# Queries, keys and values of an attention block: splitting 192 channels as 128 + 64 instead of 96 + 96

## The chip, the cores and the metric

The kernel runs on one core of one Trainium2 chip. The metric is the time of one execution in device microseconds (us). In the names of the profile, PE is TensorE's matrix unit, PEld its loading of the stationary operand (the weights), DVE is VectorE, ACT is ScalarE, POOL is GpSimd and SP is SyncE, which issues most of the DMAs; SPq is SP's queue.

## What is computed

The reference tokenizes 64 images (a regular and a deformable convolution, 196 tokens of 192 channels each), appends 32 text tokens, and runs one attention block and one quantized feed-forward block. The part that the change touches is the start of the attention block:

```python
h = _L0_tok_ref(x, ...)                      # (64, 196, 192)
h = jnp.concatenate([h, txt], axis=1)        # (64, 228, 192)
xn = _layernorm(h, axis=-1)
qkv = xn @ qkv_w.T + qkv_b                   # 192 channels -> 3 x 192
q, k, v = ...                                # 12 heads of 16 channels
qgr = jnp.linalg.qr(q, mode='reduced')[0]    # the kernel takes this from q'q (gram) and its factor
kgr = jnp.linalg.qr(k, mode='reduced')[0]
```

All of it is in 32-bit floats.

## The kernel before

The kernel is a row of stages, each with its own buffers and a block of engine programs: `tokenize`, `resample` (skipped at run time here), `qkv`, `factor`, `attend`, `ffn`. A stage starts when the one before it is over. The change is in `qkv` alone.

`qkv` works on one image per tick: 228 tokens, in two token tiles of 128 and 100 (`tiles = ((0, T0), (1, T1))`). Semaphores written out by hand order the engines, and `staged` runs the steps of one engine in a fixed order, each with a lag in images: `staged(pe, B, (2, project_qk), (1, turn_normed), (2, project_v), (3, turn))` means that in tick t TensorE projects queries and keys of image t-2, transposes the normalized tokens of image t-1, projects the values of image t-2, and makes the gram matrices and transposes of image t-3.

A projection contracts over the 192 channels. They stand on the rows (partitions) of the array as two chunks of `C` = 96 channels; chunk 0 has a 97th row of ones, against which the weights `w` hold the bias. For each token tile there are two matmuls that add up in PSUM, chunk 0 and chunk 1, with 97 and 96 rows. The stationary operand is the transposed tokens (`normed_t`, 128 or 100 columns), the moving one the weights (384 columns for queries and keys, 192 for values). Each of these matmuls of 32-bit floats shows as two records in the trace, each with its weight load; a transpose shows as one.

- `turn_normed` (L650): four transposes into `norm_ps`, of 96 channels each. `copy_normed` (L708, ScalarE) copies the result into `normed_t`.
- `project_qk` (L660): four matmuls into `qk_ps[0]` and `qk_ps[1]`, two PSUM banks. ScalarE copies the first out (`copy_qk`, L716), VectorE the second (L760).
- `project_v` (L668): four matmuls into one bank, `v_ps`; VectorE copies them out (L764).
- `turn` (L683, L690): 24 matmuls of 32 columns for the gram matrices, at three column positions of the array, and eight transposes.

SyncE loads each image in three DMAs and stores its results in five. Elsewhere in the program the lines that the prediction borrows from are L1238 in `attend`, whose matmuls use 16 rows at a time at different row positions of the array, and write all of 120 columns; and L1461, where VectorE adds a PSUM tile and one in SBUF.

Of the kernel before, what the change touches and what calls it, by code (L numbers as in the profile page):

```python
# [21 lines left out]
ALU = mybir.AluOpType  # L22
# [3 lines left out]
B = 64  # L26
# [5 lines left out]
N = NP + NT  # L32
D = 192
# [513 lines left out]
def qkv(nc, io, tokens, scratch):  # L547

    img = tokens.rearrange("g p (u d) -> (g p u) d", u=2).rearrange("(b n) d -> b n d", n=NP)
    with ExitStack() as ctx:  # L550
        def sb(name, shape, dt=F32):
            return ctx.enter_context(nc.sbuf_tensor("b_" + name, shape, dt))
# [7 lines left out]
        def two(make, name, *a):  # L560
            return [make(f"{name}{b}", *a) for b in range(2)]

        w = sb("w", [C + 1, 2, 3 * D])
        ident = sb("ident", [128, 128])
        eps = sb("eps", [128, 1])
        h = two(sb, "h", [128, 2, D])
# [2 lines left out]
        std = two(sb, "std", [128, 2])  # L569
        rstd = sb("rstd", [128, 2])  # L570
        normed = two(sb, "normed", [128, 2, D])
        normed_t = two(sb, "normed_t", [C + 1, 2, N])
        qk = two(sb, "qk", [128, 2, 2 * D])
        v = two(sb, "v", [128, 2, D])
        gram = two(sb, "gram", [C, 4, QUAD])
# [1 line left out]

        norm_ps = ps("norm_ps", [128, 512])
        qk_ps = two(ps, "qk_ps", [128, 512])
        v_ps = ps("v_ps", [128, 512])  # L580
        gram_ps = ps("gram_ps", [128, 512])
        turn_ps = ps("turn_ps", [128, 2, 512])

        w_in, setup, dve_step, fence = sem("w_in"), sem("setup"), sem("dve_step"), sem("fence")
        h_in, moments_done, std_done, normed_done, turned = (two(sem, n) for n in (
            "h_in", "moments_done", "std_done", "normed_done", "turned"))
        normed_t_done = sem("normed_t_done")
# [4 lines left out]
            "top_stored", "v_stored", "gram_stored", "qk_t_stored"))  # L592
        block = ctx.enter_context(nc.Block())
        tiles = ((0, T0), (1, T1))

        @block.sync
        def _(sp):
            sp.dma_start(w[0:C], io["qkv_w"][0:C]).then_inc(w_in, 16)
            sp.dma_start(w[C:C + 1], io["qkv_w"][C:C + 1]).then_inc(w_in, 16)
            sp.dma_start(ident[:], io["ident"]).then_inc(w_in, 16)  # L600

            def load(i, b):
                g = 2 * i + b
                sp.wait_ge(normed_done[b], i)
                sp.dma_start(h[b][:, 0, :], img[g, 0:T0]).then_inc(h_in[b], 16)
                sp.dma_start(h[b][0:NP - T0, 1, :], img[g, T0:NP]).then_inc(h_in[b], 16)
                sp.dma_start(h[b][NP - T0:T1, 1, :], io["txt"][g]).then_inc(h_in[b], 16)

            def store_v(i, b):
                g = 2 * i + b  # L610
                for t in range(2):
                    sp.wait_ge(qk_out[t], g + 1)
                sp.dma_start(scratch["top"][g], qk[b][0:HD, 0, :]).then_inc(top_stored[b], 16)
                sp.wait_ge(v_out[b], 2 * (i + 1))
                sp.dma_start(scratch["v"][g, 0:T0], v[b][:, 0]).then_inc(v_stored[b], 16)
                sp.dma_start(scratch["v"][g, T0:N], v[b][0:T1, 1]).then_inc(v_stored[b], 16)

            def store_turned(i, b):
                g = 2 * i + b
                sp.wait_ge(gram_out[b], i + 1)  # L620
                sp.dma_start(scratch["gram"][g], gram[b][:]).then_inc(gram_stored[b], 16)
                sp.wait_ge(qk_t_out[b], i + 1)
                sp.dma_start(scratch["qk_t"][g], qk_t[b][:]).then_inc(qk_t_stored[b], 16)

            staged(sp, B, (0, load), (3, store_v), (4, store_turned))
            for b in range(2):
                sp.wait_ge(top_stored[b], 16 * B // 2)
                sp.wait_ge(v_stored[b], 32 * B // 2)
                sp.wait_ge(gram_stored[b], 16 * B // 2)
                sp.wait_ge(qk_t_stored[b], 16 * B // 2)  # L630

        @block.gpsimd
        def _(pool):
            nc.gpsimd.memset(eps[:], EPS).then_inc(setup, 1)
            for b in range(2):
                nc.gpsimd.memset(normed_t[b][:], 1.0).then_inc(setup, 1)
                nc.gpsimd.memset(moments[b][:], 1.0).then_inc(setup, 1)

        @block.tensor
        def _(pe):  # L640
            pe.wait_ge(w_in, 48)
            pe.wait_ge(setup, 5)

            def turn_normed(i, b):
                g = 2 * i + b
                pe.wait_ge(normed_done[b], i + 1)
                pe.wait_ge(normed_t_done, g)
                for t, rows in tiles:
                    for c in range(2):
                        last = nc.tensor.transpose(norm_ps[0:C, N * c + T0 * t:N * c + T0 * t + rows],  # L650
                                                   normed[b][0:rows, t, C * c:C * c + C], ident[0:rows, 0:rows])
                last.then_inc(turned[b], 1)

            def project_qk(i, b):
                g = 2 * i + b
                pe.wait_ge(normed_t_done, g + 1)
                for t, rows in tiles:
                    pe.wait_ge(qk_out[t], g)
                    for c in range(2):
                        last = nc.tensor.matmul(qk_ps[t][0:rows, 0:2 * D], normed_t[b][0:C + 1 - c, c, T0 * t:T0 * t + rows],  # L660
                                                w[0:C + 1 - c, c, 0:2 * D], start=c == 0, stop=c == 1)
                    last.then_inc(qk_done[t], 1)

            def project_v(i, b):
                pe.wait_ge(v_out[1 - b], 2 * (i + b))
                for t, rows in tiles:
                    for c in range(2):
                        last = nc.tensor.matmul(v_ps[0:rows, D * t:D * t + D], normed_t[b][0:C + 1 - c, c, T0 * t:T0 * t + rows],  # L668
                                                w[0:C + 1 - c, c, 2 * D:3 * D], start=c == 0, stop=c == 1)
                last.then_inc(v_used[b], 1)  # L670

            def turn(i, b):
                g = 2 * i + b
                for t in range(2):
                    pe.wait_ge(qk_out[t], g + 1)
                pe.wait_ge(gram_out[1 - b], i + b)

                for r in range(4):
                    for t, rows in tiles:
                        for group in range(C // QUAD):  # L680
                            at = QUAD * group
                            part = qk[b][0:rows, t, C * r + at:C * r + at + QUAD]
                            last = nc.tensor.matmul(gram_ps[at:at + QUAD, QUAD * r:QUAD * r + QUAD], part, part,  # L683
                                                    start=t == 0, stop=t == 1)
                last.then_inc(gram_done, 1)
                pe.wait_ge(qk_t_out[1 - b], i + b)
                for r in range(4):
                    for t, rows in tiles:
                        at = N * (r % 2) + T0 * t
                        last = nc.tensor.transpose(turn_ps[0:C, r // 2, at:at + rows],  # L690
                                                   qk[b][0:rows, t, C * r:C * r + C], ident[0:rows, 0:rows])
                last.then_inc(qk_used[b], 1)

            staged(pe, B, (2, project_qk), (1, turn_normed), (2, project_v), (3, turn))

        @block.scalar
        def _(act):
            act.wait_ge(setup, 5)

            def norm(i, b):  # L700
                act.wait_ge(moments_done[b], 2 * (i + 1))
# [3 lines left out]
            def copy_normed(i, b):  # L705
                act.wait_ge(turned[b], i + 1)
                act.wait_ge(v_used[b], i)
                nc.scalar.activation(normed_t[b][0:C, :, :], norm_ps[0:C, 0:2 * N].rearrange("p (c n) -> p c n", c=2),  # L708
                                     ACT.Copy).then_inc(normed_t_done, 1)

            def copy_qk(i, b):
                g = 2 * i + b
                act.wait_ge(qk_done[0], g + 1)
                act.wait_ge(qk_used[b], i)
                act.wait_ge(top_stored[b], 16 * i)
                nc.scalar.activation(qk[b][:, 0, :], qk_ps[0][:, 0:2 * D], ACT.Copy).then_inc(qk_out[0], 1)  # L716

            def back(i, b):
                act.wait_ge(qk_used[b], i + 1)
# [1 line left out]
                nc.scalar.activation(qk_t[b][:].rearrange("p (a c) n -> p a (c n)", a=2), turn_ps[0:C, :, 0:2 * N],  # L721
                                     ACT.Copy).then_inc(qk_t_out[b], 1)

            staged(act, B, (0, norm), (2, copy_qk), (1, copy_normed), (3, back))

        @block.vector
        def _(dve):
            dve.wait_ge(setup, 5)

            def statistics(i, b):  # L730
                g = 2 * i + b
# [23 lines left out]

            def copy_qkv(i, b):
                g = 2 * i + b
                dve.wait_ge(qk_done[1], g + 1)
                dve.wait_ge(qk_used[b], i)
                nc.vector.tensor_copy(qk[b][0:T1, 1, :], qk_ps[1][0:T1, 0:2 * D]).then_inc(qk_out[1], 1)  # L760
                dve.wait_ge(v_used[b], i + 1)
                dve.wait_ge(v_stored[b], 32 * i)
                for t, rows in tiles:
                    nc.vector.tensor_copy(v[b][0:rows, t, :], v_ps[0:rows, D * t:D * t + D]).then_inc(v_out[b], 1)  # L764

            def back(i, b):
                g = 2 * i + b
# [1201 lines left out]
```

## Time and profile before

| | |
|---|---|
| time, median of 3 runs | 3063.1 us (3059.57 to 3068.26) |
| profiled execution | 3074.29 us, span 3072.6 us |
| busy | PE 85%, DVE 75%, ACT 63%, POOL 33% |
| `qkv` stage | its first DMA is issued at 621.8 us, its last matmuls run at 1009 us |

The span is the time from the first to the last instruction in the trace. Busy shares are averages over stages with different limits; what a change in one stage is worth is read from that stage's own rows. TensorE's busy time is modelled from the start of a matmul to its estimated end, and matmuls overlap in it, so the starts are what to read.

### The profile page before, as it was taken

How to read it: one execution, taken by the hardware profiler on the slowest of the kernel's cores; microseconds unless marked ns; L12 is line 12 of the kernel's file. 1: busy time of each engine (PE TensorE's matmuls, PEld its weight loads, DVE VectorE, ACT ScalarE, POOL GpSimd, SP SyncE). 2: the span in 40 equal slices, each digit the busy share in tenths (PEclk: the TensorE clock that was granted, in tenths of full speed). 3: DMA queues.
4: the chain of work that ended last, by engine and by line, in shares of the span. 5: the costliest groups of instructions: out<-in, count | busy, mean ns of one | idle time of the engine just before them, and what ended most of it. 6: DMA issues, size and time to landing. Idle time of an engine off the chain costs nothing. (4 is left out here: it accounts for less than half of the span.)

```text
span 3072.6 us, 84868 instructions
## 1 busy us (share of the span) xinstructions
PE 2599.3 (85%) x28296; PEld 1532.7 (50%) x28296; DVE 2292.9 (75%) x4455; ACT 1921.4 (63%) x3844; POOL 1004.4 (33%) x1746
## 2 busy tenths in 40 slices
PE   7888888679999102999999999999999994777786
PEld 3444433357777101555555555555555552445454
DVE  7999999944444593577777777777777774888887
ACT  5656566433333001678888888888888872777776
POOL 0000000000000502567677777776777660000000
PEclk9888889889999655699999999999999996999998
DMA  2222222134444603477778777877787761122221
GB/s 72 62 63 67 63 68 63 49 104 131 131 131 129 73 0 95 122 167 174 169 172 179 172 171 171 179 173 170 171 179 171 172 160 51 54 77 69 69 84 62
DMA packets 342597, 356.28 MB, mean 116 GB/s; under 512 B 191212, under 2 KB 274253, under 8 KB 342415
## 3 DMA queue, kind: packets, MB, share of 16 engines
q0 software_dynamic: 125920, 180.22, 25.9%
q1 hardware_dynamic: 176446, 164.15, 19.5%
q10 hardware_dynamic: 40176, 11.21, 1.8%
q8 instruction: 31, 0.51, 0.1%
q14 instruction: 24, 0.19, 0.0%
HBM read 114.51 MB, written 71.96 MB: 61 GB/s over the span
## 5 line engine op out<-in xcount | busy, mean ns | idle before, releaser
L1195 POOL DMA_DIRECT2D d_by_query<-d_by_head x1536 | 885.4, 585 | 390.9 <-PE d_mix_ps L1253 321.5
L1433 DVE TENSOR_REDUCE d_low<-d_mix_ps 128x2 f32<-128x456 f32 x768 | 450.7, 628 | 382.2 <-PE d_mix_ps L1253 382.0
L1380 ACT ACTIVATE d_prob<-d_mix_ps,d_low 128x228 f32<-128x228 f32 x1536 | 567.0, 452 | 150.0 <-DVE d_low L1433 137.4
L1443 DVE COPY d_prob_t<-d_turn_ps 128x480 f32<-128x480 f32 x768 | 465.7, 648 | 2.7 <-PE d_turn_ps L1267 2.6
L1253 PE MATMUL d_mix_ps<-d_by_query,d_mix_w 64*64 64x456 f32 x3072 | 415.3, 580 | 7.0 <-DMA d_by_query<-d_by_head 4.4
L1372 ACT ACTIVATE d_by_head<-d_dots_ps 120x1368 f32<-120x1368 f32 x256 | 335.9, 1312 | 112.1 <-PE d_dots_ps L1238 112.0
L1267 PEld LDWEIGHTS d_turn_ps<-d_ident,d_prob 60*128 60x128 f32 x6144 | 224.5, 140 | 285.4 <-issue 285.4
L1643 PE MATMUL e_hid_ps<-e_part,e_w1q 96*128 96x384 bf16 x1368 | 283.8, 354 | 83.1 <-DVE e_part L1796 83.1
L1238 PE MATMUL d_dots_ps<-d_k_on,d_q_on 16*120 16x228 f32 x3072 | 277.9, 388 | 8.9 <-issue 5.8
L1267 PE MATMUL d_turn_ps<-d_ident,d_prob 60*128 60x60 f32 x6144 | 276.3, 231 | 2.1 <-issue 1.3
L1225 PE MATMUL d_dots_ps<-d_qk_t,d_rinv_wide 32*32 32x228 f32 x3072 | 84.3, 374 | 184.1 <-POOL d_rinv_wide L1174 182.4
L205 PE MATMUL a_off_ps<-a_conv_w,a_patch_t 128*128 128x512 f32 x392 | 231.6, 720 | 0.0
L1643 PEld LDWEIGHTS e_hid_ps<-e_part,e_w1q 96*128 96x128 bf16 x1368 | 138.1, 104 | 180.3 <-issue 90.5
L1238 PEld LDWEIGHTS d_dots_ps<-d_k_on,d_q_on 16*120 16x120 f32 x3072 | 180.0, 184 | 75.2 <-issue 73.1
L424 POOL MEMSET r_ones<- 1x128 f32 x1 | 0.2, 195 | 617.9 <-POOLq L112 617.9
L1710 ACT ACTIVATE e_act<-e_hid_ps,e_b,e_w_scale 128x384 f32<-128x384 f32 x228 | 152.2, 667 | 69.6 <-PE e_hid_ps L1643 63.6
L1284 PE MATMUL d_out_ps<-d_prob_t,d_v 128*32 128x240 f32 (+1 forms) x3072 | 186.4, 375 | 1.4 <-DVE d_res L1461 0.7
L660 PE MATMUL b_qk_ps<-b_w,b_normed_t 97*128 97x384 f32 (+3 forms) x512 | 179.4, 493 | 0.6 <-ACT b_normed_t L708 0.6
L1616 POOL DMA_DIRECT2D out<-e_res x38 | 20.9, 550 | 454.6 <-DVE e_res L1818 454.6
L1253 PEld LDWEIGHTS d_mix_ps<-d_by_query,d_mix_w 64*64 64x64 f32 x3072 | 96.5, 133 | 140.7 <-issue 135.2
L245 ACT ACTIVATE a_away<-a_off_ps 128x512 f32<-128x512 f32 x98 | 58.6, 598 | 157.9 <-DVE a_sampled L343 141.3
L205 PE MATMUL a_mod_ps<-a_conv_w,a_patch_t 128*128 128x352 f32 x392 | 156.6, 526 | 0.0
(168 smaller groups left out, 4178.0 us busy)
## 6 DMA issues: line engine op xcount, KB each, us to landing
d_by_query<-d_by_head POOLq DMA_DIRECT2D x1536, 106.9 KB, 4.9
s_qk_t<-b_qk_t SPq DMA_DIRECT2D x64, 342.0 KB, 3.0
d_qk_t<-s_qk_t SPq DMA_DIRECT2D x64, 342.0 KB, 3.3
a_window<-windows SPq DMA_DIRECT2D x49, 306.0 KB, 2.8
a_patch_t<-patches_t SPq DMA_DIRECT2D x49, 256.0 KB, 3.0
e_h<-s_h SPq DMA_DIRECT2D x38, 288.0 KB, 3.5
e_h_again<-s_h SPq DMA_DIRECT2D x38, 288.0 KB, 2.9
out<-e_res POOLq DMA_DIRECT2D x38, 288.0 KB, 3.2
```

What stands on the lines that cost most here:

```text
L205: last = nc.tensor.matmul(out[:, 0:hi - lo], patch_t[b][:, c, u, :], conv_w[:, c, lo:hi], start=False, stop=c == 1)
L660: last = nc.tensor.matmul(qk_ps[t][0:rows, 0:2 * D], normed_t[b][0:C + 1 - c, c, T0 * t:T0 * t + rows], w[0:C + 1 - c, c, 0:2 * D], start= ...
L1195: pool.dma_start(by_query[b][to:to + HG * (SUB - 1) + 1:HG], by_head[k][SLOTS * SUB * s:SLOTS * SUB * (s + 1), slot, :]).then_inc(relayed[ ...
L1238: last = nc.tensor.matmul(dots_ps[0:ROWS_P, slot, N * t:N * t + N], q_on[b][rows, bank, HALF_N * t:HALF_N * t + ROWS_P], k_on[b][rows, ban ...
L1253: last = nc.tensor.matmul(mix_ps[s][to:to + HALF_ROWS, 0:2 * N], mix_w[rows:rows + HALF_ROWS, :], by_query[b][rows:rows + HALF_ROWS, 2 * q ...
L1267: last = nc.tensor.transpose(view(turn_ps[u][:, 4 * SUB * H * t + 2 * SUB * c + SUB * s:], [4 * SUB, H], [1, SUB]), prob[q % 2][s][rows, c ...
L1284: last = nc.tensor.matmul(natural(out_ps[rows:rows + QUAD, NPAD * (r - lo):]), v32[b][0:keys, t, x, :], prob_t[b][0:keys, t, x, :], start= ...
L1372: nc.scalar.activation(by_head[k][:], dots_ps[0:ROWS_P, :, 0:2 * N], ACT.Square).then_inc(squared, 1)
L1380: last = nc.scalar.activation(prob[q % 2][s][:, c, 0:N], mix_ps[s][:, N * c:N * c + N], ACT.Exp, scale=-1.0, bias=low[q % 2][:, s, c:c + 1])
L1433: nc.vector.tensor_reduce(low[q % 2][:, s, :], mix_ps[s][:, 0:2 * N].rearrange("p (c n) -> p c n", c=2), AX_X, ALU.min).then_inc(lows_done, 1)
L1443: nc.vector.tensor_copy(prob_t[b][:, :, :, at:at + 4 * SUB], view(turn_ps[u][:], [4 * SUB * H, 2], [4 * SUB, H], [1, 4 * SUB]))\
L1643: last = nc.tensor.matmul(hid_ps[f % 3][:, 0:T], w1q[:, c, 128 * f:128 * f + 128], part[b][:, r, c, :], start=(r, c) == (0, 0), stop=(r, c ...
```

## The change

The 192 channels are split as 128 + 64. The first 128 channels fill the array's rows: one matmul for each token tile against `w_main`. The 64 that remain take half of the rows, so those of token tile 0 are laid on rows 0 to 63 and those of token tile 1 on rows 64 to 127, each against its own copy of the remaining weights (`w_rest`, held twice). There is no row of ones: the bias is loaded once on all 128 partitions (`bias`), and VectorE adds it while it takes the results out of PSUM. VectorE now takes out all four results; ScalarE's `copy_qk` is gone, and its `copy_normed` is in two instructions. The values get a PSUM bank for each token tile. At the stage's start SyncE issues six DMAs before the first tokens where it issued three.

```diff
-        w = sb("w", [C + 1, 2, 3 * D])
+        w_main = sb("w_main", [128, 3 * D])
+        w_rest = sb("w_rest", [128, 3 * D])
+        bias = sb("bias", [128, 3 * D])
-        normed_t = two(sb, "normed_t", [C + 1, 2, N])
+        normed_t = two(sb, "normed_t", [128, 2 * N])
-        v_ps = ps("v_ps", [128, 512])
+        v_ps = two(ps, "v_ps", [128, 512])
...
+        REST = D - 128
+        REST_OF = (N + T1, N)
...
-            sp.dma_start(w[0:C], io["qkv_w"][0:C]).then_inc(w_in, 16)
-            sp.dma_start(w[C:C + 1], io["qkv_w"][C:C + 1]).then_inc(w_in, 16)
-            sp.dma_start(ident[:], io["ident"]).then_inc(w_in, 16)
+            sp.dma_start(ident[:], io["ident"]).then_inc(w_in, 16)
+            sp.dma_start(w_main[0:C], io["qkv_w"][0:C, 0]).then_inc(w_in, 16)
+            sp.dma_start(w_main[C:128], io["qkv_w"][0:128 - C, 1]).then_inc(w_in, 16)
+            for half in (0, REST):
+                sp.dma_start(w_rest[half:half + REST], io["qkv_w"][128 - C:C, 1]).then_inc(w_in, 16)
+            row = io["qkv_w"][C:C + 1, 0]
+            sp.dma_start(bias[:], bass.AP(row.tensor, row.offset, [[0, 128], [1, 3 * D]])).then_inc(bias_in, 16)
...
             def turn_normed(i, b):
                 g = 2 * i + b
                 pe.wait_ge(normed_done[b], i + 1)
                 pe.wait_ge(normed_t_done, g)
                 for t, rows in tiles:
-                    for c in range(2):
-                        last = nc.tensor.transpose(norm_ps[0:C, N * c + T0 * t:N * c + T0 * t + rows],
-                                                   normed[b][0:rows, t, C * c:C * c + C], ident[0:rows, 0:rows])
-                last.then_inc(turned[b], 1)
+                    nc.tensor.transpose(norm_ps[:, T0 * t:T0 * t + rows], normed[b][0:rows, t, 0:128],
+                                        ident[0:rows, 0:rows])
+                nc.tensor.transpose(norm_ps[0:REST, REST_OF[0]:REST_OF[0] + T0], normed[b][:, 0, 128:D], ident[:])
+                nc.tensor.transpose(norm_ps[:, REST_OF[1]:REST_OF[1] + T1], normed[b][0:T1, 1, D - 128:D],
+                                    ident[0:T1, 0:T1]).then_inc(turned[b], 1)
+
+            def rest_of(b, t):
+                return normed_t[b][REST * t:REST * t + REST, REST_OF[t]:REST_OF[t] + tiles[t][1]]
...
                 for t, rows in tiles:
                     pe.wait_ge(qk_out[t], g)
-                    for c in range(2):
-                        last = nc.tensor.matmul(qk_ps[t][0:rows, 0:2 * D], normed_t[b][0:C + 1 - c, c, T0 * t:T0 * t + rows],
-                                                w[0:C + 1 - c, c, 0:2 * D], start=c == 0, stop=c == 1)
-                    last.then_inc(qk_done[t], 1)
+                    nc.tensor.matmul(qk_ps[t][0:rows, 0:2 * D], normed_t[b][:, T0 * t:T0 * t + rows], w_main[:, 0:2 * D],
+                                     start=True, stop=False)
+                for t, rows in tiles:
+                    nc.tensor.matmul(qk_ps[t][0:rows, 0:2 * D], rest_of(b, t), w_rest[REST * t:REST * t + REST, 0:2 * D],
+                                     start=False, stop=True).then_inc(qk_done[t], 1)
...
+                for t, rows in tiles:
+                    nc.tensor.matmul(v_ps[t][0:rows, 0:D], normed_t[b][:, T0 * t:T0 * t + rows], w_main[:, 2 * D:3 * D],
+                                     start=True, stop=False)
+                for t, rows in tiles:
+                    last = nc.tensor.matmul(v_ps[t][0:rows, 0:D], rest_of(b, t),
+                                            w_rest[REST * t:REST * t + REST, 2 * D:3 * D], start=False, stop=True)
...
-                nc.scalar.activation(normed_t[b][0:C, :, :], norm_ps[0:C, 0:2 * N].rearrange("p (c n) -> p c n", c=2),
-                                     ACT.Copy).then_inc(normed_t_done, 1)
+                nc.scalar.activation(normed_t[b][:, 0:N + T1], norm_ps[:, 0:N + T1], ACT.Copy)
+                nc.scalar.activation(normed_t[b][0:REST, N + T1:2 * N], norm_ps[0:REST, N + T1:2 * N], ACT.Copy)\
+                  .then_inc(normed_t_done, 1)
...
             def copy_qkv(i, b):
...
-                nc.vector.tensor_copy(qk[b][0:T1, 1, :], qk_ps[1][0:T1, 0:2 * D]).then_inc(qk_out[1], 1)
+                dve.wait_ge(top_stored[b], 16 * i)
+                dve.sem_inc(fence)
+                for t, rows in tiles:
+                    dve.wait_ge(qk_done[t], g + 1)
+                    nc.vector.tensor_tensor(qk[b][0:rows, t, :], qk_ps[t][0:rows, 0:2 * D], bias[0:rows, 0:2 * D],
+                                            ALU.add).then_inc(qk_out[t], 1)
                 dve.wait_ge(v_used[b], i + 1)
                 dve.wait_ge(v_stored[b], 32 * i)
                 for t, rows in tiles:
-                    nc.vector.tensor_copy(v[b][0:rows, t, :], v_ps[0:rows, D * t:D * t + D]).then_inc(v_out[b], 1)
+                    nc.vector.tensor_tensor(v[b][0:rows, t, :], v_ps[t][0:rows, 0:D], bias[0:rows, 2 * D:3 * D],
+                                            ALU.add).then_inc(v_out[b], 1)
```

TensorE's program for the projections of one tick, in the loop's body, before the change. The numbers at the end of a row are the partitions and columns written, "x2" stands for the two chunks of channels:

```order
L660 MATMUL b_qk_ps<-b_w,b_normed_t 128x384 x2
L660 MATMUL b_qk_ps<-b_w,b_normed_t 100x384 x2
L650 MATMUL b_norm_ps<-b_ident,b_normed 96x128 x2
L650 MATMUL b_norm_ps<-b_ident,b_normed 96x100 x2
L668 MATMUL b_v_ps<-b_w,b_normed_t 128x192 x2
L668 MATMUL b_v_ps<-b_w,b_normed_t 100x192 x2
L683 MATMUL b_gram_ps<-b_qk 32x32 x24
```

The same place after the change (its lines are numbered anew; L671 and L680 are the matmuls of 128 channels, L674 and L683 those of the remaining 64, L698 is the gram matrices):

```order
L671 MATMUL b_qk_ps<-b_w_main,b_normed_t 128x384
L671 MATMUL b_qk_ps<-b_w_main,b_normed_t 100x384
L674 MATMUL b_qk_ps<-b_w_rest,b_normed_t 128x384
L674 MATMUL b_qk_ps<-b_w_rest,b_normed_t 100x384
L656 MATMUL b_norm_ps<-b_ident,b_normed 128x128
L656 MATMUL b_norm_ps<-b_ident,b_normed 128x100
L658 MATMUL b_norm_ps<-b_ident,b_normed 64x128
L659 MATMUL b_norm_ps<-b_ident,b_normed 128x100
L680 MATMUL b_v_ps<-b_w_main,b_normed_t 128x192
L680 MATMUL b_v_ps<-b_w_main,b_normed_t 100x192
L683 MATMUL b_v_ps<-b_w_rest,b_normed_t 128x192
L683 MATMUL b_v_ps<-b_w_rest,b_normed_t 100x192
```

The number of matmuls is the same (four, four and four); what moved is that the two second matmuls of each projection now stand next to each other, use 64 rows instead of 96, and are at different rows of the array.

VectorE's program from one image's queries and keys to its values, before:

```order
L760 COPY b_qk<-b_qk_ps 100x384
L764 COPY b_v<-b_v_ps 128x192
L764 COPY b_v<-b_v_ps 100x192
L747 RECIPROCAL b_rstd<-b_std 128x2
L752 TENSOR_SCALAR b_normed<-b_h,b_moments,b_rstd 128x192
```

and after:

```order
L773 TENSOR_TENSOR b_qk<-b_qk_ps,b_bias 128x384
L773 TENSOR_TENSOR b_qk<-b_qk_ps,b_bias 100x384
L778 TENSOR_TENSOR b_v<-b_v_ps,b_bias 128x192
L778 TENSOR_TENSOR b_v<-b_v_ps,b_bias 100x192
L756 RECIPROCAL b_rstd<-b_std 128x2
```

VectorE has one more instruction ahead of the values, and the copies have become additions; the steps behind them are as they were.

## Rows read from the trace of the kernel before

**Rows 1.** The page: busy tenths in 40 slices of 76.8 us.

```profile
PE   7888888679999102999999999999999994777786
PEclk9888889889999655699999999999999996999998
```

**Rows 2.** Stretch 700 to 980 us: busy time of each engine, clock, DMA.

```profile
700.00:980.00 280.00, 280.00 (x3587) 208.31 (x3585) 136.41 (x518) 105.59 (x190) 0.00 (x0) 1.00 0.47 132
```

**Rows 3.** Timeline of PE, one image: start, length, records (x).

```profile
804.28 2.77 PE L660 MATMUL b_qk_ps<-b_w,b_normed_t 97*128 97x384 f32 x8
806.90 0.56 PE L650 MATMUL b_norm_ps<-b_ident,b_normed 128*96 128x128 f32 x4
807.29 1.49 PE L668 MATMUL b_v_ps<-b_w,b_normed_t 97*128 97x192 f32 x8
808.71 0.70 PE L683 MATMUL b_gram_ps<-b_qk 128*32 128x32 f32 x48
809.35 1.00 PE L690 MATMUL b_turn_ps<-b_ident,b_qk 128*96 128x128 f32 x8
810.19 0.51 PE L660 MATMUL b_qk_ps<-b_w,b_normed_t 97*128 97x384 f32 x1
```

**Rows 4.** Waits of the stretch 700 to 980 us: total, times, longest.

```profile
DVE b_qk L760 <- PE b_qk_ps L660: 72.2, 48, 1.6
DVE b_v L764 <- PE b_v_ps L668: 57.0, 47, 1.3
```

**Rows 5.** Timeline of PE in attention: two groups of three matmuls, back to back.

```profile
1800.22 0.36 PE L1238 MATMUL d_dots_ps<-d_k_on,d_q_on 16*120 16x228 f32 x3
1800.41 0.36 PE L1238 MATMUL d_dots_ps<-d_k_on,d_q_on 16*120 16x228 f32 x3
```

**Rows 6.** Timeline of PE where values end and gram matrices begin.

```profile
808.29 0.49 PE L668 MATMUL b_v_ps<-b_w,b_normed_t 96*100 96x192 f32 x2
...
808.46 0.32 PE L668 MATMUL b_v_ps<-b_w,b_normed_t 96*100 96x192 f32 x1
808.71 0.26 PE L683 MATMUL b_gram_ps<-b_qk 128*32 128x32 f32 x6
```

**Rows 7.** Timeline of PE where gram matrices end and transposes begin.

```profile
809.23 0.19 PE L683 MATMUL b_gram_ps<-b_qk 100*32 100x32 f32 x1
809.35 0.31 PE L690 MATMUL b_turn_ps<-b_ident,b_qk 128*96 128x128 f32 x1
```

**Rows 8.** L1238 right after full-array transposes: first and second group of three.

```profile
1803.03 0.46 PE L1238 MATMUL d_dots_ps<-d_k_on,d_q_on 16*120 16x228 f32 x3
...
1803.32 0.36 PE L1238 MATMUL d_dots_ps<-d_k_on,d_q_on 16*120 16x228 f32 x3
```

**Rows 9.** Groups by line: count, then busy us, mean ns, idle before.

```profile
L760 DVE COPY b_qk<-b_qk_ps 100x384 f32<-100x384 f32 x64 | 35.7, 558 | 99.1 <-PE b_qk_ps L660 99.1
L1461 DVE TENSOR_TENSOR d_res<-d_out_ps,d_h 114x384 f32<-114x384 f32 x64 | 35.7, 558 | 11.4 <-PE d_out_ps L1313 10.8
...
L716 ACT ACTIVATE b_qk<-b_qk_ps 128x384 f32<-128x384 f32 x64 | 31.4, 490 | 4.1 <-PE b_qk_ps L660 1.4 <-issue 0.2
```

**Rows 10.** Timeline of SP's queue for one image: four of its eight issues.

```profile
806.50 0.38 SPq L605 DMA_DIRECT2D b_h<-s_tokens  x1
807.06 0.29 SPq L606 DMA_DIRECT2D b_h<-s_tokens  x1
807.53 0.32 SPq L607 DMA_DIRECT2D b_h<-txt  x1
808.20 0.34 SPq L613 DMA_DIRECT2D s_top<-b_qk  x1
```

**Rows 11.** Timeline of the stage's start: SP's queue and VectorE.

```profile
621.82 0.33 SPq L598 DMA_DIRECT2D b_w<-qkv_w  x1
...
622.98 0.51 SPq L605 DMA_DIRECT2D b_h<-s_tokens  x1
...
627.14 0.62 DVE L736 BATCH_NORM_STATS2 b_stats<-b_h 128x6 f32<-128x192 f32 x2 [6.98 <-DMA b_h<-txt]
```

More of the change, by code:

```diff
@@ L579, in qkv @@
         qk_ps = two(ps, "qk_ps", [128, 512])
-        v_ps = ps("v_ps", [128, 512])
+        v_ps = two(ps, "v_ps", [128, 512])
         gram_ps = ps("gram_ps", [128, 512])
         turn_ps = ps("turn_ps", [128, 2, 512])
-        w_in, setup, dve_step, fence = sem("w_in"), sem("setup"), sem("dve_step"), sem("fence")
+        w_in, bias_in, setup, dve_step, fence = (sem(n) for n in ("w_in", "bias_in", "setup", "dve_step", "fence"))
         h_in, moments_done, std_done, normed_done, turned = (two(sem, n) for n in (
@@ L635, in _ @@
             for b in range(2):
-                nc.gpsimd.memset(normed_t[b][:], 1.0).then_inc(setup, 1)
                 nc.gpsimd.memset(moments[b][:], 1.0).then_inc(setup, 1)
@@ L640, in _ @@
         def _(pe):
-            pe.wait_ge(w_in, 48)
-            pe.wait_ge(setup, 5)
+            pe.wait_ge(w_in, 16)
+            pe.wait_ge(setup, 3)
             def turn_normed(i, b):
@@ L656, in project_qk @@
                 pe.wait_ge(normed_t_done, g + 1)
+                pe.wait_ge(w_in, 80)
                 for t, rows in tiles:
                     pe.wait_ge(qk_out[t], g)
-                    for c in range(2):
-                        last = nc.tensor.matmul(qk_ps[t][0:rows, 0:2 * D], normed_t[b][0:C + 1 - c, c, T0 * t:T0 * t + rows],
-                                                w[0:C + 1 - c, c, 0:2 * D], start=c == 0, stop=c == 1)
-                    last.then_inc(qk_done[t], 1)
+                    nc.tensor.matmul(qk_ps[t][0:rows, 0:2 * D], normed_t[b][:, T0 * t:T0 * t + rows], w_main[:, 0:2 * D],
[3 more added lines that the diff above has]
+                                     start=False, stop=True).then_inc(qk_done[t], 1)
             def project_v(i, b):
@@ L666, in project_v @@
                 for t, rows in tiles:
-                    for c in range(2):
-                        last = nc.tensor.matmul(v_ps[0:rows, D * t:D * t + D], normed_t[b][0:C + 1 - c, c, T0 * t:T0 * t + rows],
-                                                w[0:C + 1 - c, c, 2 * D:3 * D], start=c == 0, stop=c == 1)
+                    nc.tensor.matmul(v_ps[t][0:rows, 0:D], normed_t[b][:, T0 * t:T0 * t + rows], w_main[:, 2 * D:3 * D],
[3 more added lines that the diff above has]
+                                            w_rest[REST * t:REST * t + REST, 2 * D:3 * D], start=False, stop=True)
                 last.then_inc(v_used[b], 1)
@@ L697, in _ @@
         def _(act):
-            act.wait_ge(setup, 5)
+            act.wait_ge(setup, 3)
             def norm(i, b):
@@ L707, in copy_normed @@
                 act.wait_ge(v_used[b], i)
-                nc.scalar.activation(normed_t[b][0:C, :, :], norm_ps[0:C, 0:2 * N].rearrange("p (c n) -> p c n", c=2),
-                                     ACT.Copy).then_inc(normed_t_done, 1)
[L711 to L716, printed above, removed]
+                nc.scalar.activation(normed_t[b][:, 0:N + T1], norm_ps[:, 0:N + T1], ACT.Copy)
+                nc.scalar.activation(normed_t[b][0:REST, N + T1:2 * N], norm_ps[0:REST, N + T1:2 * N], ACT.Copy)\
+                  .then_inc(normed_t_done, 1)
             def back(i, b):
@@ L722, in back @@
                                      ACT.Copy).then_inc(qk_t_out[b], 1)
-            staged(act, B, (0, norm), (2, copy_qk), (1, copy_normed), (3, back))
+            staged(act, B, (0, norm), (1, copy_normed), (3, back))
         @block.vector
         def _(dve):
-            dve.wait_ge(setup, 5)
+            dve.wait_ge(setup, 3)
             def statistics(i, b):
@@ L757, in copy_qkv @@
                 g = 2 * i + b
-                dve.wait_ge(qk_done[1], g + 1)
+                dve.wait_ge(bias_in, 16)
                 dve.wait_ge(qk_used[b], i)
-                nc.vector.tensor_copy(qk[b][0:T1, 1, :], qk_ps[1][0:T1, 0:2 * D]).then_inc(qk_out[1], 1)
+                dve.wait_ge(top_stored[b], 16 * i)
[4 more added lines that the diff above has]
+                                            ALU.add).then_inc(qk_out[t], 1)
                 dve.wait_ge(v_used[b], i + 1)
```

## Prediction

> **What bounds the kernel now.** I read the page first, for where the stage lies. The slices show TensorE at 9 tenths and its clock at 9 in slices 10 to 13, which is about 690 to 1000 us [rows 1]; this is the `qkv` stage. The busy time of a stretch inside it settles what bounds it: TensorE is busy in all of 280 us, at a granted clock of 1.00 (2.4 GHz), while VectorE is busy for 136.41 us and ScalarE for 105.59 us [rows 2]. The waits say the same: the longest are VectorE's, for TensorE's queries/keys and values, 1.2 to 1.5 us each time [rows 4]. So the stage's pace is TensorE's, and the timeline of one image is the thing to take apart [rows 3]: one image takes 810.19 - 804.28 = 5.91 us, of which queries and keys take 2.62, the transposes 0.39, the values 1.42, the gram matrices 0.64 and the last transposes 0.84. With 64 images, 0.1 us in the tick is worth 6.4 us. The stages behind it start when it ends, so what it gains reaches the end.
>
> **What the change removes.** Queries and keys are eight records, one every 2.62 / 8 = 0.327 us (0.32 of it is the 384 columns; the first has 0.02 more). The values are one every 0.17 us [rows 6]. The pace follows the moving columns, not the rows filled, so 128 rows instead of 97 cost nothing. What is gained hangs on whether the two half-height matmuls run at the same time. The nearest rows are those of L1238, which stand at different rows of the array and write 120 columns, as the new ones write 128 and 100: three start together, and the next three 0.19 us later [rows 5]. One alone needs two records of 228 columns, and at the pace above (384 columns in 0.32 us) a record is 0.19 us. So three matmuls take the time of one, and each three are the first (or the second) records of three matmuls. I take the same for the two halves: the four records of the remaining 64 channels take the time of two. That removes 2 x 0.32 = 0.64 us from queries and keys and 2 x 0.163 = 0.33 us from the values: 0.97 us per tick.
>
> **What it adds on TensorE.** The array's layout changes more often. Before, it changes twice in a tick. From the values to the 32-column gram matrices the last record of 192 columns starts at 808.46 and the next at 808.71: 0.25 where 0.16 would do [rows 6]. From gram to full transposes it is 0.12 us behind a record of 32 columns, which at the same pace is 0.03 [rows 7]. No such gap stands between queries/keys, transposes and values, all in the full array [rows 3]. So a change of layout costs 0.09 to 0.10 us. After it, the first weight load is not hidden either: behind such a change the second group of L1238 starts 0.29 us after the first, instead of 0.19 [rows 8, 5], so 0.10 for about 120 columns of a two-record matmul.
>
> In the new order, layout changes stand at: main to halves in queries/keys, halves to transposes, main to halves in the values. The fourth, halves to gram, replaces one that was there. Three more changes make 3 x 0.095 = 0.285 us; the exposed weight loads are 0.10 twice, and about 0.05 ahead of the transposes, half as much since these need one record. Together 0.535 us. The four transposes keep their moving columns (128 and 100, twice). One of them now writes 64 partitions: does it change the layout? The program as built addresses it to all four column groups of the array, and the 96-column transposes cost no gap [rows 3], so I take zero; the other end is two changes with their loads, 0.27 us.
>
> Sum: 5.91 - 0.97 + 0.535 = 5.47 us per tick, or -0.44; by pieces queries/keys 2.62 to 2.26, transposes 0.39 to 0.44, values 1.42 to 1.29. Over 64 images that is -28 us.
>
> The Trainium skill puts the gain of packing with a dimension of at most 64 at "up to 2x" (TensorEngine Tiling (Array Packing), Theoretical Speedup). By that alone the tick would lose the full 0.97 us and the kernel 62 us; the rows above take more than half of it back.
>
> **The other engines.** VectorE gets one more instruction and turns copies into additions. A copy and an addition of PSUM with SBUF cost the same: 558 ns each at 384 columns [rows 9]. So +0.56 us per tick, and 136.41 us in 47.4 ticks is 2.9 us; it becomes 3.45 of 5.47. Its order matters more than its share: the two additions of queries/keys (1.1 us) must be done when the values are, which are 0.44 + 1.29 = 1.7 us later. That is covered by 0.6 us. Behind that the way from values to normalized tokens is unchanged, and TensorE wants these only in its next tick. If this cover were gone, each 0.1 us of lateness would be 6 us. ScalarE loses its 490 ns copy of 384 columns [rows 9] and copies 328 and 128 columns where it copied 456; a second instruction costs less than the 490 ns that go, and ScalarE has over half of its time free [rows 2].
>
> SyncE is the tightest: it issues eight DMAs per image, at 0.47 to 0.67 us from issue to issue where it doesn't wait [rows 10], so about 4.5 us against a tick of 5.91. At 5.47 it still fits, with 0.9 us in hand. At 0.7 us per issue it would be the bound, at 5.6.
>
> **The start.** SyncE issues six DMAs before the first tokens, not three. The three took 622.98 - 621.82 = 1.16 us [rows 11], so three more are +1.16. They also carry about 0.95 MB, not 0.51, at the 132 GB/s of the stretch [rows 2] up to 3.3 us if the tokens queue behind all of it. I take +2, between 1.2 and 3.5, since part of the weights can land while the rest is issued. VectorE waits for these tokens with its first step of the stage, at 627.14 [rows 11], so it is on the path. The memory fills that GpSimd no longer makes lay beside those DMAs.
>
> **Total.** -28 + 2 = -26 us. Against the profiled execution (3074.3) that is 3048; it lies 11 us over the median of the runs, so against the median: 3063.1 - 26 = 3037 us, -0.85%. Unknown sizes inside this case: gap 0.09 to 0.10, exposed load 0.05 to 0.10 each, start 1.2 to 3.5, and 0.05 us of pace for what I can't see: 3025 to 3048.
>
> **The rivals.**
> - *A 64-column transpose counts as a change of layout.* No 64-column one at full height is in the trace. Then the tick is 5.74, and the time 3063 - 11 + 2 = 3054. Chance 0.10.
> - *The layout changes cost nothing here.* Tick 4.94, 3003 us, unless SyncE's 4.5 to 5 us bound it first. All changes in the trace speak against it. Chance 0.05.
> - *Records stay in order.* Each half has two records, and those of the second half may wait until the first half's second has begun; then four records take the time of three: +0.32 and +0.16 on my sum, tick 5.95, time 3063 + 3 + 2 = 3068, no change within what is measured. What speaks against it are three records that start together twice, 0.19 us apart [rows 5]. Chance 0.06. The Trainium skill has the rule that would do this: matmuls are in program order, start and end, with no reordering (TensorE: Matmul & The Clock Gate, Part 3). The rows of L1238 do not fit it, since there a matmul's second record starts after the first records of its two neighbours.
> - *The halves don't overlap at all, slower.* The place is L674 and L683 after the change: both halves accumulate into banks that the main matmuls have just written, which L1238 does not do. With four records in a row the tick is 5.47 + 0.97 = 6.44, +34 + 2: 3099 us. It decides for slower once the halves take over 0.45 us more than I say. Chance 0.05.
> - *Another queue becomes the bound*, SyncE or VectorE, at a tick of 5.6 to 5.75: 3047 to 3056. For it speaks how near SyncE is; against it, that its issues leave 1.4 us of each tick over now. Chance 0.08.
>
> **How the numbers follow.** My forecast has the remaining 0.66. Its range of 3025 to 3048, with the first and the last rival taken in, gives 3020 to 3057 for 8 in 10. A measurement of this kernel can tell about 0.3% (9 us) from no change. Faster by more: the forecast, the cheap layout changes, and half of the first and last rival: 0.79. Within 0.3%: half of those two, and the in-order case: 0.14. Slower: 0.07.
>
> **What would show it.** In the changed kernel's timeline an image should take 5.47 us of TensorE, with L674 starting in pairs a few ns apart, 0.43 us to the second pair, and 0.25 us (L680 to L683) and 0.41 us (L671 to L674) at the changes, where 0.16 and 0.32 is the stream. L656 to L659 should take 0.44 with no gap around L658. VectorE should still wait for the values, and SyncE for something in each tick. The first statistics should start about 2 us later, counted from the stage's first DMA. The prediction is wrong if L674's records start one by one, if a gap stands on both sides of L658, or if TensorE's records stop being back to back.

## The result

The changed kernel takes 3038.89 us (median of 5 runs, 3026.19 to 3042.68), the kernel before 3063.1 us (5 runs, 3059.57 to 3068.26). The ratio is 0.9916 with a 95% interval of 0.9898 to 0.9935: 0.84% faster, 24 us. The forecast was 3037 us. That the median lies within 2 us of it is in part luck, since single times of the changed kernel lie up to 16 us apart; the stage's own times, below, are the better test.

The page of the profile after, answering to [rows 1]. The stage is again in slices 10 to 13, with the clock at 9:

```profile
PE   7888888779999004999999999999999994887876
PEclk9998888779999555999999999999999996889898
```

A stretch inside the stage, answering to [rows 2] (busy time of PE, PEld, DVE, ACT, POOL, then clock, DMA share, GB/s):

```profile
700.00:970.00 270.00, 270.00 (x3786) 175.72 (x3785) 168.65 (x593) 89.42 (x198) 0.00 (x0) 1.00 0.51 141
```

TensorE is still busy all the time at the full granted clock, and so still sets the pace. The timeline of one image is what answers to [rows 3]:

```profile
800.61 1.48 PE L671 MATMUL b_qk_ps<-b_w_main,b_normed_t 128*128 128x384 f32 x4
802.02 0.91 PE L674 MATMUL b_qk_ps<-b_w_rest,b_normed_t 64*128 64x384 f32 x4
802.86 0.41 PE L656 MATMUL b_norm_ps<-b_ident,b_normed 128*128 128x128 f32 x2
803.12 0.27 PE L658 MATMUL b_norm_ps<-b_ident,b_normed 128*64 128x128 f32 x1
803.23 0.25 PE L659 MATMUL b_norm_ps<-b_ident,b_normed 100*128 100x100 f32 x1
803.32 0.84 PE L680 MATMUL b_v_ps<-b_w_main,b_normed_t 128*128 128x192 f32 x4
804.08 0.59 PE L683 MATMUL b_v_ps<-b_w_rest,b_normed_t 64*128 64x192 f32 x4
804.60 0.70 PE L698 MATMUL b_gram_ps<-b_qk 128*32 128x32 f32 x48
805.24 1.00 PE L705 MATMUL b_turn_ps<-b_ident,b_qk 128*96 128x128 f32 x8
806.08 0.51 PE L671 MATMUL b_qk_ps<-b_w_main,b_normed_t 128*128 128x384 f32 x1
```

From start to start the image takes 806.08 - 800.61 = 5.47 us: 2.25 for queries and keys, 0.46 for the transposes, 1.28 for the values, 0.64 and 0.84 as before. The four records of L674 take 0.84 us where four of the same 384 columns take 1.41 in L671.

The waits of this stretch, answering to [rows 4]. VectorE still waits for TensorE at both places, now 1.0 and 0.8 us each time, where it was 1.5 and 1.2:

```profile
DVE b_qk L773 <- PE b_qk_ps L674: 46.9, 49, 1.2
DVE b_v L778 <- PE b_v_ps L683: 39.0, 50, 0.8
```

A short window at the halves of queries and keys shows their overlap. The first records of both halves start at 802.02, 7 ns apart; the second ones start at 802.43 and 802.45; the transposes follow at 802.86:

```profile
802.02 0.59 PE L674 MATMUL b_qk_ps<-b_w_rest,b_normed_t 64*128 64x384 f32 x2
...
802.43 0.50 PE L674 MATMUL b_qk_ps<-b_w_rest,b_normed_t 64*100 64x384 f32 x2
802.86 0.33 PE L656 MATMUL b_norm_ps<-b_ident,b_normed 128*128 128x128 f32 x1
```

And the start of the stage, answering to [rows 11]. The first statistics start 629.54 - 622.19 = 7.35 us after the first DMA, before it was 5.32:

```profile
622.19 0.33 SPq L609 DMA_DIRECT2D b_ident<-ident  x1
...
625.37 0.43 SPq L605 DMA_DIRECT2D b_h<-s_tokens  x1
...
629.54 0.62 DVE L745 BATCH_NORM_STATS2 b_stats<-b_h 128x6 f32<-128x192 f32 x2 [8.96 <-DMA b_h<-txt]
```

### The profile page after: what moved, and what is told of

It reads as the page before. It is cut to its first block and busy times, and to the rows that moved or that the text cites. A ratio compares the mean times of both kernels' runs of the same rounds, so it can differ in the third digit from the quotient of the medians.

```text
span 3040.9 us, 84875 instructions
## 1 busy us (share of the span) xinstructions
PE 2565.6 (84%) x28296; PEld 1476.7 (49%) x28296; DVE 2326.4 (77%) x4519; ACT 1892.2 (62%) x3844; POOL 1003.9 (33%) x1744
## 5 line engine op out<-in xcount | busy, mean ns | idle before, releaser
L730 ACT ACTIVATE b_qk_t<-b_turn_ps 96x912 f32<-96x912 f32 x64 | 59.3, 926 | 142.1 <-PE b_turn_ps L705 142.1
```

## The experiments

The theory was that of the prediction: the two halves overlap, which is worth 0.97 us per image, and each change of the array's layout takes about 0.095 us of it back, with a weight load on top. In the table, "image" is the time from image to image in the steady part of the stage in the profile, and "stage" the time from its first DMA to the first DMA of the stage behind it (`factor`), also from the profile. Whole times are medians. The kernel before was run anew beside each group of kernels: 5 times with the change (3063.1 us), 7 times with same_rows, one_fewer, grouped and no_halves (3062.47 us), and 13 times with the last three (3062.65 us, the one in the table). Each ratio is to the runs of its own group.

| kernel | image, us | stage, us | time, us | ratio to before (95%) |
|---|---|---|---|---|
| before | 5.91 | 395.2 | 3062.65 | |
| the change | 5.47 | 370.4 | 3038.89 | 0.9916 (0.9898 to 0.9935) |
| same_rows | 6.44 | 435.8 | 3095.13 | 1.0105 (1.0083 to 1.0128) |
| one_fewer | 5.29 | 360.2 | 3034.49 (one run) | |
| grouped | 5.12 | 349.2 | 3017.03 | 0.9840 (0.9822 to 0.9858) |
| no_halves | 4.55 | 310.6 | 2977.15 (one run) | |
| dve_copies | 5.91 | 395.8 | 3062.11 | 1.0004 (0.9983 to 1.0026) |
| act_queue | 5.47 | 367.7 | 3036.85 | 0.9925 (0.9904 to 0.9946) |
| grouped_act | 5.12 | 345.9 | 3011.92 | 0.9835 (0.9813 to 0.9858) |

**Halves that can't overlap.** Both token tiles' remaining channels on rows 0 to 63. Besides the lines shown, the values' matmuls take `w_rest[0:REST]` too, the last transpose writes 64 partitions instead of 128, and ScalarE copies 228 and 228 columns instead of 328 and 128:

```diff
...
-                return normed_t[b][REST * t:REST * t + REST, REST_OF[t]:REST_OF[t] + tiles[t][1]]
+                return normed_t[b][0:REST, REST_OF[t]:REST_OF[t] + tiles[t][1]]
...
-                                     w_rest[REST * t:REST * t + REST, 0:2 * D]
+                                     w_rest[0:REST, 0:2 * D]
...
```

> The changed kernel, but the remaining 64 channels of both token tiles stand on rows 0 to 63, so that the two halves can't run at the same time; layouts change as often as in the changed kernel. My theory (the gain is the overlap of the halves, 0.97 us per tick, less 0.53 for changes of layout): the tick goes from 5.467 to 5.467 + 0.64 + 0.33 = 6.44 us, the time to about 3039 + 62 = 3101 us, 1.2% slower than before. Rival (the time depends on rows or on the order alone, and the halves' place doesn't matter): tick stays at 5.47, time at 3039. Rival (the records stay in order, and only neighbours overlap): the changed kernel would then already be slower than it is; here +0.48 instead of +0.97, tick 5.95.

Its timeline for one image (rows that carry the difference):

```profile
802.47 1.55 PE L674 MATMUL b_qk_ps<-b_w_rest,b_normed_t 64*128 64x384 f32 x4
803.96 0.42 PE L656 MATMUL b_norm_ps<-b_ident,b_normed 128*128 128x128 f32 x2
...
805.18 0.91 PE L683 MATMUL b_v_ps<-b_w_rest,b_normed_t 64*128 64x192 f32 x4
806.02 0.70 PE L698 MATMUL b_gram_ps<-b_qk 128*32 128x32 f32 x48
```

The halves of queries and keys take 1.49 us from start to the next line's start instead of 0.84, those of the values 0.84 instead of 0.52: +0.65 and +0.32. The image takes 6.44 us, as the theory said; the rivals had 5.47 and 5.95. The kernel is 1.05% slower than before, 3095.13 us against 3101 forecast. The same split of the channels, in the same order, goes from a gain of 24 us to a loss of 33. The transposes, the other thing that was touched on TensorE, keep their pace: 0.45 us from 803.96 to 804.41, as against 0.46. This shows that the overlap is the gain, and what the layout changes cost without it, the weight loads behind them included: 6.44 - 5.91 = 0.53 us per image, against 0.535 in the sum.

**Fewer changes of layout.** Two orders with the same matmuls. The first puts the values' halves right behind those of queries and keys (4 changes in an image, not 5), the second both halves behind all full-height work (3 changes). For the first, the values' halves also have to come ahead of the values' full-height matmuls, so `start` and `stop` change places:

```diff
                 for t, rows in tiles:
-                    nc.tensor.matmul(v_ps[t][0:rows, 0:D], normed_t[b][:, T0 * t:T0 * t + rows], w_main[:, 2 * D:3 * D],
-                                     start=True, stop=False)
+                    nc.tensor.matmul(v_ps[t][0:rows, 0:D], rest_of(b, t),
+                                     w_rest[REST * t:REST * t + REST, 2 * D:3 * D], start=True, stop=False)
                 for t, rows in tiles:
-                    last = nc.tensor.matmul(v_ps[t][0:rows, 0:D], rest_of(b, t),
-                                            w_rest[REST * t:REST * t + REST, 2 * D:3 * D], start=False, stop=True)
+                    last = nc.tensor.matmul(v_ps[t][0:rows, 0:D], normed_t[b][:, T0 * t:T0 * t + rows],
+                                            w_main[:, 2 * D:3 * D], start=False, stop=True)
...
-            staged(pe, B, (2, project_qk), (1, turn_normed), (2, project_v), (3, turn))
+            staged(pe, B, (2, project_qk), (2, project_v), (1, turn_normed), (3, turn))
```

The second:

```diff
...
+            def project_rest(i, b):
+                for t, rows in tiles:
+                    nc.tensor.matmul(qk_ps[t][0:rows, 0:2 * D], rest_of(b, t), w_rest[REST * t:REST * t + REST, 0:2 * D],
+                                     start=False, stop=True).then_inc(qk_done[t], 1)
+                for t, rows in tiles:
+                    last = nc.tensor.matmul(v_ps[t][0:rows, 0:D], rest_of(b, t),
+                                            w_rest[REST * t:REST * t + REST, 2 * D:3 * D], start=False, stop=True)
+                last.then_inc(v_used[b], 1)
...
-            staged(pe, B, (2, project_qk), (1, turn_normed), (2, project_v), (3, turn))
+            staged(pe, B, (2, project_qk), (1, turn_normed), (2, project_v), (2, project_rest), (3, turn))
```

> The changed kernel with another order: main queries/keys, halves of queries/keys, halves of values, main values, transposes, gram: 4 changes of layout instead of 5. My theory: one change (0.095) and one exposed two-record load (0.10) less, but behind the halves a two-record load is exposed (0.10) where it was a transpose's (0.05): tick 5.467 - 0.145 = 5.32, and the hidden 0.02 us ahead of the values gone: 5.30 to 5.32. Rival (no price for a change): 5.47.

> The changed kernel with the halves of both projections put together behind the full-height matmuls: main queries/keys, transposes, main values, halves of queries/keys, halves of values, gram. The layout of the array then changes 3 times in a tick instead of 5, and one two-record weight load (0.10) and one transpose load (0.05) less is exposed. My theory (0.095 us per change and the exposed loads): tick 5.467 - 2 x 0.095 - 0.15 = 5.13 us, 64 x 0.34 = 22 us, time about 3017. Rival (a change of layout costs nothing once work is queued, and the gaps are semaphore waits): tick 5.47, same time. Rival (SyncE's eight issues bound below about 5.2): tick 5.2 to 5.4 and TensorE with gaps.

One image of the second, from queries and keys to gram:

```profile
801.74 1.48 PE L671 MATMUL b_qk_ps<-b_w_main,b_normed_t 128*128 128x384 f32 x4
803.05 0.36 PE L656 MATMUL b_norm_ps<-b_ident,b_normed 128*128 128x128 f32 x2
...
803.45 0.84 PE L677 MATMUL b_v_ps<-b_w_main,b_normed_t 128*128 128x192 f32 x4
804.22 0.91 PE L682 MATMUL b_qk_ps<-b_w_rest,b_normed_t 64*128 64x384 f32 x4
804.95 0.50 PE L685 MATMUL b_v_ps<-b_w_rest,b_normed_t 64*100 64x192 f32 x4
805.38 0.70 PE L700 MATMUL b_gram_ps<-b_qk 128*32 128x32 f32 x48
```

L671 to the transposes takes 1.31 us where it took 1.41 to the halves: the change is gone. The two kinds of halves follow each other without a gap (0.73 and 0.43 us, where they took 0.84 and 0.52 with changes on both sides). The image takes 5.12 us against 5.13 forecast; with one change fewer it takes 5.29 against 5.30 to 5.32. The rival without a price had 5.47 for both. TensorE is busy in 240.00 of 240 us here, so the rival in which SyncE binds falls as well. So a change of layout has a price, on a full queue too, and all three orders agree on its size. How it divides into a gap and a weight load is read from the starts alone.

Nor is the gap ahead of the halves a wait for the bank that the main matmul has just written, which in the changed kernel could not be told apart. In grouped the last record ahead of the halves of queries and keys belongs to the values, which go to another bank:

```profile
803.96 0.33 PE L677 MATMUL b_v_ps<-b_w_main,b_normed_t 128*100 128x192 f32 x1
```

The halves start 804.22 - 803.96 = 0.26 us later, where the stream takes 0.16: the same 0.09 to 0.10 us as before, though the stream into their own banks was over about 1 us earlier, when the transposes followed L671 at 803.05.

The ratio of 0.9840 is that of a kernel 45 us faster than before; the time is 3017.03 us, with 3017 forecast.

**What binds next.** The matmuls of the remaining 64 channels are left out, so the outputs are those of 128 channels:

> Leaves out the matmuls of the remaining 64 channels, so queries, keys and values come from 128 channels alone. It shows what bounds the tick once TensorE is cheap. TensorE's pieces: 1.31 + 0.39 + 0.70 + 0.64 + 0.84 and no change but the two at gram: 3.9 us. My theory: SyncE's eight DMA issues bind first, at 4.5 to 4.8 us, and TensorE shows gaps. Rival: VectorE binds, at 3.41 busy and 0.4 of its own waits, 3.8 to 3.9, and the tick is 3.9 to 4.0.

TensorE is no longer busy all the time. SyncE's queue, for two images in a row:

```profile
849.86 0.34 SPq L621 DMA_DIRECT2D s_top<-b_qk  x1
...
854.54 0.34 SPq L621 DMA_DIRECT2D s_top<-b_qk  x1
...
858.91 0.34 SPq L621 DMA_DIRECT2D s_top<-b_qk  x1
```

The same issue comes back after 4.68 and 4.37 us, and VectorE now waits for the tokens' DMA (the waits of 700 to 910 us):

```profile
DVE b_stats L739 <- DMA b_h<-txt: 31.8, 45, 1.3
```

SyncE's queue itself hardly waits for anyone. This is all of its waiting in the same 210 us:

```profile
SPq L620 <- DVE b_qk L767: 1.3, 5, 0.4
```

SyncE is the next bound, at 4.55 us per image in the mean of this stretch, as forecast (4.5 to 4.8), and VectorE, with 156.54 us busy in 210, is not. Grouped, at 5.12, is 0.6 us away from it.

**VectorE's part alone.** The kernel before, with VectorE copying both results; ScalarE's `copy_qk` goes (not shown):

```diff
...
-                dve.wait_ge(qk_done[1], g + 1)
                 dve.wait_ge(qk_used[b], i)
-                nc.vector.tensor_copy(qk[b][0:T1, 1, :], qk_ps[1][0:T1, 0:2 * D]).then_inc(qk_out[1], 1)
+                dve.wait_ge(top_stored[b], 16 * i)
+                dve.sem_inc(fence)
+                for t, rows in tiles:
+                    dve.wait_ge(qk_done[t], g + 1)
+                    nc.vector.tensor_copy(qk[b][0:rows, t, :], qk_ps[t][0:rows, 0:2 * D]).then_inc(qk_out[t], 1)
```

> The kernel before with one part of the change alone: VectorE copies both results of queries and keys, and ScalarE none; channels stay 96 + 96 and the bias stays in the matmul. My theory (VectorE's added 0.56 us per tick lies beside TensorE): tick 5.907 as before, time within 0.3% of before. Rival (the handover to VectorE costs on the path, and the change gains more on TensorE than it shows): tick 0.1 to 0.5 longer, 6 to 30 us slower.

The ratio is 1.0004 (0.9983 to 1.0026) and the image takes 5.91 us: no difference that can be measured. This part of the change is free where it stands, as copies; the additions were not run by themselves.

**The weights from another queue.** ScalarE issues the six DMAs of weights, bias and identity; SyncE starts with the tokens:

```diff
-            sp.dma_start(ident[:], io["ident"]).then_inc(w_in, 16)
-            sp.dma_start(w_main[0:C], io["qkv_w"][0:C, 0]).then_inc(w_in, 16)
...
+            act.dma_start(ident[:], io["ident"]).then_inc(ident_in, 16)
+            act.dma_start(w_main[0:C], io["qkv_w"][0:C, 0]).then_inc(w_in, 16)
...
```

> The changed kernel with its six DMAs of weights, bias and identity issued by ScalarE, which is idle then, and the first tokens first in SyncE's queue. My theory (issues and bytes ahead of the tokens cost 2.03 us at the start): first statistics 1.1 + 2.0 to 3 us sooner than 7.35 us after the stage's first DMA, so at 4 to 5 us, and 2.5 to 3.3 us less in all; the tick stays at 5.467. Rival (the bytes compete for the same DMA engines whichever queue they are in): under 1 us.

The first statistics start 4.89 us after the stage's first DMA, where they took 7.35 (forecast 4 to 5), and the stage takes 367.7 us instead of 370.4, so 2.7 us less, inside the forecast; the rival had under 1. In the whole time it can't be told: 3036.85 us against 3038.89, with intervals that overlap. It was not separated how much of the 2.7 us is issues and how much is bytes.

**Both edits.** The version that the experiments point to, with the two diffs above together:

> Both edits, the halves of both projections together and the weights from ScalarE's queue. If the gains add: tick 5.13, start 2.5 to 3 us shorter, time about 3039 - 22 - 3 = 3014 us, 1.6% below before. Rival (another queue binds below 5.3): 3020 to 3030.

The stage takes 345.9 us, 3.4 less than grouped alone, and the kernel 3011.92 us (forecast 3014), ratio 0.9835 (0.9813 to 0.9858): twice the gain of the change. The step from grouped (3017.03) is inside the intervals.

## Why the prediction was right

**The bound** was right: TensorE in the stage, busy throughout before and after. One reading given for it was not: the longest waits of the stretch are not VectorE's but ScalarE's, at 2.4 us each. They are for TensorE too, so the conclusion stands:

```profile
ACT b_qk_t L721 <- PE b_turn_ps L690: 112.6, 47, 2.4
```

**The overlap** was read from L1238 [rows 5] and held for halves of 64 rows that accumulate into banks just written. By same_rows it is worth 0.65 and 0.32 us per image, against 0.64 and 0.33.

**The layout changes** were the term that halved the gain. 0.535 us was forecast, 0.53 is what same_rows shows. By pieces: from the last record of L671 to L674, and from L680 to L683, it is 0.42 and 0.26 us where the stream has 0.32 and 0.16, so 0.09 to 0.10 for the change; from the first to the second record of a half it is 0.41 and 0.25, so another 0.09, where the sum had 0.10 for the weight load. Queries and keys came to 2.25 us (forecast 2.26), the values to 1.28 (1.29), the transposes to 0.46 (0.44). By the "up to 2x" of the Trainium skill (TensorEngine Tiling (Array Packing), Theoretical Speedup) the image would take 4.94 us; the trace has 5.47, and the difference is this term.

**The 64-column transpose** changes no layout: L658 starts 0.09 us after the 100-column record ahead of it and L659 0.11 us after it, both the stream's own pace. That rival had 5.74. The in-order rival had 5.95, and falls with the pairs at 802.02 and 802.43. The Trainium skill states a strict order of matmuls, in start and in end (TensorE: Matmul & The Clock Gate, Part 3); this trace does not agree: the last record of tile 0 starts 17 ns after the last of tile 1, which stands behind it in the program. The serial rival's 6.44 us is what same_rows takes.

**VectorE and SyncE** stayed under cover. VectorE has 168.65 us in 49.4 images, 3.41 us each (forecast 3.45), and 0.8 us of cover ahead of the values (0.6). SyncE's own pace is 4.55 us by no_halves, where its issues had added up to 4.5. In the changed kernel its queue still waits 48.2 us in 49.4 images, 1.0 us each (forecast 0.9 in hand).

**The start** was +2.03 us, forecast +2. That value was picked from a range of 1.2 to 3.5, so its closeness is luck.

**The sum.** The stage took 395.2 us before and 370.4 after: -24.9 us, against -26. The ticks gave -26.6 over the 63 steps from the first projection to the last. 64 times 0.44 was 28. Of the missing 1.6 us, 0.4 is that there are 63 such steps and 1.0 lies at the first one, which takes 6.90 us instead of 6.31. That step runs from 635.09 to 641.99, and the granted clock is 0.50 until 640 us and 0.73 in 640 to 642; before, the step began at 632.61, and the clock was 0.88 already in 636 to 638. More of the first step is at the lower level, which fits the longer time. The start took 2.1 back, the end gave 0.4. That the medians differ by 24.2 fits. The profiled pair differs by 31.6 us, which does not: in this pair `attend`, which the change doesn't touch, is 8.9 us shorter (below), and the other stages took 2.2 back.

Two small slips in the working change nothing: the ticks of the rival with another queue give 3045 to 3055 us, not 3047 to 3056, and the chances as they were shared out add up to 0.80, 0.15 and 0.05, not 0.79, 0.14 and 0.07.

## What to carry to other kernels

Where a contraction fills the array's rows badly, try laying the leftovers of two tiles on different halves of the rows; here they ran at the same time, and it paid only because they did. Count the changes of layout in the order of the whole tick, here about 0.09 us each and up to as much again for the weight load behind it, and put all packed matmuls of a tick in one group: here that took the gain from 24 to 45 us for no added work. Before a cheaper TensorE is expected to pay, add up what the other queues need for an image, DMA issues included.

## What the runs showed of the hardware

**The second records of two halves change places.** The program has the matmul of tile 0 ahead of that of tile 1. In the changed kernel the first records start in this order, but of the second ones that of tile 1, whose stationary operand has 100 columns, starts 17 ns sooner (the row at 802.43 opens with 64\*100). It is so in all 64 images, for queries and keys and for the values; in same_rows, where both are on the same rows, all 64 keep the program's order.

This bears on semaphores. The values have one for both tiles, on the matmul of tile 1:

```profile
804.33 0.34 PE L683 MATMUL b_v_ps<-b_w_rest,b_normed_t 64*100 64x192 f32 x2
```

Tile 0's last record is the later of the two. VectorE begins to read tile 0 at 804.81, and that record's estimated end is 804.67. Whether this distance is always there was not tested; queries and keys have a semaphore for each tile.

**The start of `attend` varies from run to run.** From the end of `factor` to the first DMA of `ffn` the profiles of these nine kernels, whose code is the same there, took between 1380 and 1396 us. The granted clock of the first 150 us differs with it. In the kernel before (1396 us), in the changed one (1387 us) and in act_queue (1380 us), the granted clock (third number from the right) is 0.68, 0.78 and 0.81:

```profile
1182.00:1332.00 150.00, 120.51 (x1446) 65.59 (x1446) 65.19 (x120) 83.68 (x154) 84.51 (x149) 0.68 0.59 144
```

```profile
1157.00:1307.00 150.00, 115.95 (x1512) 65.27 (x1514) 69.65 (x128) 87.77 (x161) 88.83 (x157) 0.78 0.65 152
```

```profile
1156.00:1306.00 150.00, 119.45 (x1622) 67.49 (x1622) 73.85 (x134) 92.83 (x172) 92.06 (x163) 0.81 0.68 156
```

In grouped it is 0.68 with 1394 us, in same_rows 0.80 with 1381 us, and in the other four between 0.68 with 1393 us and 0.79 with 1383 us. Ahead of it TensorE stands idle through `factor`, and the clock is at its lower level of 1.2 GHz (the 5 in the slices of the page). How soon it gets back to 2.4 GHz differs between runs; why was not tested. For a change in one stage this means that the image's own time in the profile tells far more than the whole time, which tells 9 us: it is 5.907 us both in before and in dve_copies, and 5.467 us both in the change and in act_queue. The stage's time lies between: it is 395.2 and 395.8 us in the first two.
